# One statistics instruction for two interleaved nodes, and x loaded plainly and added by VectorE

## The edit

The statistics of two nodes are taken by one instruction, which reads the two nodes interleaved (`p n f -> p f n`) and gives its two sets of three numbers (one for the even, one for the odd elements), so that each set belongs to one node; the five small operations that put the two halves of a node together are gone. x is loaded with plain DMAs by SyncE into three buffers in `home`, three tiles ahead, and a `tensor_tensor` of VectorE at the end of `selected` adds it. GpSimd issues the windows alone, and the windows of tile i also wait for `selected(i-3)`.

```diff
+        xt = [home[:, b * TN * D:(b + 1) * TN * D].rearrange("p (n f) -> p n f", f=D) for b in range(3)]
...
-        bn = [prod[:, :, :].rearrange("p n f -> p (n f)")[:, b * TN * 6:(b + 1) * TN * 6].rearrange(
-            "p (n w) -> p n w", w=6) for b in range(2)]
+        BN = 3
+        bn = [prod[:, :, :].rearrange("p n f -> p (n f)")[:, b * TN * 3:(b + 1) * TN * 3].rearrange(
+            "p (q w) -> p q w", w=6) for b in range(BN)]
+
+        def by_node(i, np_, nj):
+            return bn[i % BN][0:np_, 0:nj // 2, :].rearrange("p q (h w) -> p (q h) w", h=2)
...
 # SyncE
+            def x_rows(i):
+                sp.dma_start(part(xt[i % 3], i), tile_rows(x, i)).then_inc(s_x[i % 3], 16)
+
+            sp.wait_ge(s_er, 1)
+            for i in range(3):
+                x_rows(i)
...
             for i in range(TILES + 1):
+                if i + 3 <= TILES:
+                    sp.wait_ge(s_sel, i + 1)
+                    x_rows(i + 3)
                 sp.wait_ge(s_y, i + 1)
                 sp.dma_start(tile_rows(out, i), part(wt[i % WR], i)).then_inc(s_st[i % WR], 16)
...
 # GpSimd
-            def add_nodes(i):
-                pool.wait_ge(s_sel, i + 1)
-                for c in halves_of(i):
-                    gp.dma_start(part(wt[i % WR], i)[:, c, :], tile_rows(x, i)[:, c, :], accum_op=ALU.add
-                                 ).then_inc(s_x[i % 3], 16)
...
+                if i >= 3:
+                    pool.wait_ge(s_sel, i - 2)
                 for q in range(QN) if i < TILES else range(1):
...
-                if i:
-                    add_nodes(i - 1)
-            add_nodes(TILES)
...
 # ScalarE, root(i)
-                deviation(fin[i % 2][0:np_, 0, 0:nj], fin[i % 2][0:np_, 0, 0:nj], eps[0:np_, :]).then_inc(s_sd, 1)
+                deviation(fin[i % 2][0:np_, 0, 0:nj], by_node(i, np_, nj)[:, :, 2], eps[0:np_, :]).then_inc(s_sd, 1)
...
 # VectorE, selected(i)
-                V.copy_predicated(w, along(pnone(i)[0:np_, 0:nj]), over(crow[0:np_, :], nj)).then_inc(s_sel, 1)
+                step(V.copy_predicated(w, along(pnone(i)[0:np_, 0:nj]), over(crow[0:np_, :], nj)))
+                dve.wait_ge(s_x[i % 3], 16 * (i // 3 + 1))
+                V.tensor_tensor(w, w, part(xt[i % 3], i), ALU.add).then_inc(s_sel, 1)
 # VectorE, moments(i)
-                for j in range(nj):
-                    ins = V.bn_stats(b6[:, j, :], y[:, j, :])
-                step(ins)
-                f = fin[i % 2][0:np_, :, 0:nj]
-                V.tensor_tensor(f[:, 3, :], b6[:, :, 1], b6[:, :, 4], ALU.add)
-                V.tensor_tensor(f[:, 4, :], b6[:, :, 2], b6[:, :, 5], ALU.add)
-                step(V.tensor_tensor(f[:, 5, :], b6[:, :, 1], b6[:, :, 4], ALU.subtract))
-                step(V.tensor_tensor(f[:, 5, :], f[:, 5, :], f[:, 5, :], ALU.mult))
-                V.scalar_tensor_tensor(f[:, 0, :], f[:, 5, :], float(D // 4), f[:, 4, :], ALU.mult, ALU.add
-                                       ).then_inc(s_bn, 1)
+                dve.wait_ge(s_sel, i + 1)
+                for q in range(nj // 2):
+                    ins = V.bn_stats(bn[i % BN][0:np_, q, :], y[:, 2 * q:2 * q + 2, :].rearrange("p n f -> p f n"))
+                ins.then_inc(s_bn, 1)
 # VectorE, factors(i)
-                V.scalar_tensor_tensor(f[:, 2, :], f[:, 3, :], -0.5, f[:, 1, :], ALU.mult, ALU.mult).then_inc(s_rb, 1)
+                V.scalar_tensor_tensor(f[:, 2, :], by_node(i, np_, nj)[:, :, 1], -1.0, f[:, 1, :], ALU.mult, ALU.mult
+                                       ).then_inc(s_rb, 1)
```

More of the change, by code:

```diff
@@ L384, in part @@
             return t[0:XP, 0:4, :] if i == TILES else t[:, :, :]
-        def halves_of(i):
-            return cut(TN, 26) if i < TILES else cut(4, 4)
         slot_of = slots[0:NB * SB, :].rearrange("(p k s) f -> k s p f", k=KB, s=SB)
@@ L623, in _ @@
                            qidx[0:np_, i * QN + q:i * QN + q + 1], s_win[i % 3])
-                if i:
-                    add_nodes(i - 1)
-            add_nodes(TILES)
-            for b in range(3):
-                pool.wait_ge(s_x[b], sum(16 * len(halves_of(i)) for i in range(b, TILES + 1, 3)))
         @block.scalar
@@ L1313, in moments @@
                 y = wt[i % WR][0:np_, 0:nj, :]
-                dve.wait_ge(s_x[i % 3], sum(16 * len(halves_of(t)) for t in range(i % 3, i + 1, 3)))
-                b6 = bn[i % 2][0:np_, 0:nj, :]
-                for j in range(nj):
-                    ins = V.bn_stats(b6[:, j, :], y[:, j, :])
-                step(ins)
-                f = fin[i % 2][0:np_, :, 0:nj]
-                V.tensor_tensor(f[:, 3, :], b6[:, :, 1], b6[:, :, 4], ALU.add)
-                V.tensor_tensor(f[:, 4, :], b6[:, :, 2], b6[:, :, 5], ALU.add)
-                step(V.tensor_tensor(f[:, 5, :], b6[:, :, 1], b6[:, :, 4], ALU.subtract))
-                step(V.tensor_tensor(f[:, 5, :], f[:, 5, :], f[:, 5, :], ALU.mult))
-                V.scalar_tensor_tensor(f[:, 0, :], f[:, 5, :], float(D // 4), f[:, 4, :], ALU.mult, ALU.add
-                                       ).then_inc(s_bn, 1)
+                dve.wait_ge(s_sel, i + 1)
+                for q in range(nj // 2):
+                    ins = V.bn_stats(bn[i % BN][0:np_, q, :], y[:, 2 * q:2 * q + 2, :].rearrange("p n f -> p f n"))
+                ins.then_inc(s_bn, 1)
             def factors(i):
```

## The computation

```python
def reference(x, src, dst, edge_attr, W1, W2, att_l, att_r, bias, gamma, beta):
    e = leaky_relu((x * att_r).sum(-1)[dst] + (concat([x[src], edge_attr]) @ W1.T * att_l).sum(-1))
    alpha = segment_softmax(e, dst)
    h = segment_sum((x @ W2.T)[src] * alpha[:, None], dst, N)      # zero rows where no edge ends
    g = layernorm(h + bias) * gamma + beta
    return layernorm(x + g)                                       # the dense pass: every node
```

## Where the time went without the edit

| | before |
|---|---|
| time, median of 3 | 1066.75 us |
| the profiled execution's own time | 1058.87 us |
| its span in the profile | 1057.1 us |
| VectorE busy | 836.5 us (79%) |
| ScalarE busy | 460.6 us (44%) |
| GpSimd busy | 643.2 us (61%) |
| DMA mean over the span | 133 GB/s |

### Profiler output for the unedited kernel

One profiled execution on the slowest core, in us unless ns is written; L12 is line 12 of the kernel. 1 busy time (PEld: TensorE's weight loads), 2 busy tenths in 40 slices (PEclk: granted clock), 3 DMA queues, 4 the chain that ended last, 5 costly groups with the idle time before them and its releaser, 6 DMA issues.

```text
span 1057.1 us, 8201 instructions
## 1 busy us (share of the span) xinstructions
PE 247.1 (23%) x1644; PEld 217.2 (21%) x1644; DVE 836.5 (79%) x2217; ACT 460.6 (44%) x1282; POOL 643.2 (61%) x657
## 2 busy tenths in 40 slices
PE   1031000000128866666666571000000000000000
PEld 0010000000027765666556570000000000000000
DVE  8979999999768999899899864049968787887830
ACT  1200200000006555454454542000687978897898
POOL 4678877776477777777774000677766675767100
PEclk9985555555559988888888855555555555555555
DMA  6634047773213333233332110248799888989813
GB/s 147 204 87 147 17 148 249 229 242 86 62 32 67 77 66 71 64 67 64 65 67 55 38 38 15 54 107 202 181 254 253 232 233 255 243 240 261 208 80 131
DMA packets 89657, 141.03 MB, mean 133 GB/s; under 512 B 64190, under 2 KB 65265, under 8 KB 87490
## 3 DMA queue, kind: packets, MB, share of 16 engines
q0 software_dynamic: 27472, 67.51, 27.7%
q1 hardware_dynamic: 60978, 69.99, 20.7%
q10 hardware_dynamic: 1156, 3.01, 0.9%
HBM read 97.64 MB, written 42.82 MB: 133 GB/s over the span
## 4 chain that ended last, share of the span: by engine, by line
DVE 51%; ACT 13%; PE 10%; POOL 10%; DMA 9%; issue 6%; DVEq 0%; ACTq 0%; POOLq 0%; SPq 0%
ACT xs L769 12%; POOL xs L555 8%; DVE yard L1047 6%; DVE yard L1211 6%; DVE arx L1050 5%; PE psA L838 5%; PE psG L849 3%; DVE prod L1317 3%; DMA out_dram<-xs 3%; DVE prod L1061 2%; DVE yard L1232 2%; DMA xs<-in_x_dram 2%; DVE elb L1064 2%; DVE st L1219 2%; DMA xs<-slot_rows,qidx 2%
## 5 line engine op out<-in xcount | busy, mean ns | idle before, releaser
L596 POOL DMA_INDIRECT xs<-in_x_dram,srcb x392 | 401.6, 1025 | 130.5 <-issue 128.3
L769 ACT ACTIVATE xs<-xs,arx 128x64 f32<-128x64 f32 (+1 forms) x784 | 261.3, 425 | 3.9 <-DVE arx L1332 3.9
L555 POOL DMA_INDIRECT xs<-slot_rows,qidx x196 | 187.8, 958 | 95.1 <-issue 56.6
L838 PE MATMUL psA<-yard,xs 128*65 128x128 f32 x784 | 122.4, 313 | 26.3 <-DVE yard L1211 25.3
L1317 DVE BATCH_NORM_STATS2 prod<-xs 128x6 f32<-128x64 f32 (+1 forms) x784 | 100.7, 208 | 13.2 <-DMA xs<-in_x_dram 13.2
L838 PEld LDWEIGHTS psA<-yard,xs 128*65 128x65 f32 x784 | 103.9, 160 | 35.4 <-DVE yard L1211 32.1
L849 PE MATMUL psG<-w,yard 65*128 65x129 f32 x784 | 109.0, 293 | 0.0
L1211 DVE TENSOR_SCALAR yard<-iota,lrb,wb 128x128 f32<-128x128 f32 x392 | 107.4, 360 | 0.5
L849 PEld LDWEIGHTS psG<-w,yard 65*128 65x128 f32 x784 | 103.0, 209 | 1.0
L1307 DVE COPY_PREDICATED xs<-psT,xs 128x1664 f32<-128x1664 int32 (+1 forms) x16 | 30.3, 1893 | 83.0 <-DMA xs<-slot_rows,qidx 83.0
L709 ACT COPY yard<-psA 65x384 f32<-65x384 f32 x132 | 60.9, 462 | 28.9 <-PE psG L849 21.4
(11 more groups left out here) (241 smaller groups left out, 578.3 us busy)
## 6 DMA issues: line engine op xcount, KB each, us to landing
yard<-in_x_dram SPq DMA_DIRECT2D x30, 832.0 KB, 4.4
xs<-in_x_dram POOLq DMA_DIRECT2D x30, 832.0 KB, 10.7
out_dram<-xs SPq DMA_DIRECT2D x15, 1664.0 KB, 6.4
slot_rows<-yard SPq DMA_DIRECT2D x64, 192.0 KB, 2.3
xs<-in_x_dram,srcb POOLq DMA_INDIRECT x392, 2.6
xs<-slot_rows,qidx POOLq DMA_INDIRECT x196, 4.1
home<-in_edge_attr_dram SPq DMA_DIRECT2D x1, 3072.0 KB
end_rows<-xs SPq DMA_DIRECT2D x2, 392.0 KB
```

The source lines that it names most:

```text
L555: gp.indirect_dma_start(to, None, table, bass.IndirectOffsetOnAxis(ap=numbers, axis=0)).then_inc(s, 16)
L596: gp.indirect_dma_start(xs[:, g % RING, 0:D], None, x[:, :], bass.IndirectOffsetOnAxis(ap=srcb[:, g:g + 1], axis=0)).then_inc(s_gs[c], 16)
L769: ins = A.activation(wt[i % WR][0:np_, j, :], wt[i % WR][0:np_, j, :], ACT.Identity, bias=fin[i % 2][0:np_, 2, j:j + 1], scale=fin[i % 2][ ...
L838: ins = T.matmul(psA[0:E1, u % 2, j * BK:(j + 1) * BK], xs[:, (k * EP + b0 + j) % RING, :], hotw[u % 4][:, j, :], start=True, stop=True)
```

## Expected

A three-tile loop through five buffers, 62.2 us, was taken to bound the dense pass; VectorE 1.0 us more and landing 1.9 us less gave 0.9 us less, 4 to 5 us over about five passes: 1062 us, range 1052 to 1074.

## Timing with the edit

New time over old: 1.0183, so slower.

The changed kernel takes 1084.83 us (median of four runs, 1084.08 to 1087.81) against 1065.39 us before: a ratio of 1.0183, 95% interval 1.0132 to 1.0234. It is slower by some 19 us. The two profiles are further apart than that, 25.0 us, because the profiled execution before (1058.87 us) was faster than the four timed ones (1062.08 to 1067.85 us).

A forecast was written before the change was run, and what follows sets the result against it.

The forecast's parts named there:

- a loop that is 0.9 us shorter: Dense pass, loop of three tiles: VectorE's 1.0 us more against the landing's 1.9 us less, net 0.9 us less a loop.
- 1.0 us more on VectorE: VectorE's part of the loop: addition about 3.65 us more, statistics 1.55 us less, five small operations 1.1 us less.
- 1.9 us less in the landing: Landing of the last window in the loop: from 5.89 us to an estimated 4 us without the adding transfers.
- the issue of the windows: GpSimd's 13 windows in the loop: given no change; only the issue time for the adds was called off the loop.
- What sets the pace: Dense pass: no engine is full; a loop through the five buffers, 62.2 us for three tiles, sets the pace.
- about five passes: Dense pass: 0.9 us less a loop, over about five passes, was to save 4 to 5 us.
- The low landing of 2.8 us: Windows before any add was issued: median landing 2.8 us, set against 5.89 us for the last landing in the loop.
- The rival: Plain loads keep the landing at 5.9 us, or interleaved read slower: 1072 us; slower by over 0.5% had chance 0.25.

## Afterwards

### Why the prediction was wrong

The main cause of the loss is the plain load of x, which SyncE issues right behind each store. Store and load, 3.41 MB, then run beside the last windows (GpSimd's indirect DMAs of table rows) of the tile that the loop waits for. The landing of the last window, the time from its issue until its rows are there, grew from 5.9 to 7.6 us a loop, and where the windows were issued sooner, to 10 us. Leaving these loads out gave back 14.1 us (1084.83 to 1070.70 us), and 26.3 us in a kernel whose addition read its second operand from PSUM (1083.45 to 1057.19 us). With the addition cut into pieces, moving the same loads into GpSimd's stream behind the windows gave back 20.9 us (1089.30 to 1068.40 us). These pairs are from different sessions, between which the kernel before moved by up to 3 us, well under the smallest of these gains.

The prediction added up a loop that is 0.9 us shorter: 1.0 us more on VectorE, 1.9 us less in the landing. The measured loop is 5.0 us longer: 1.1 us on VectorE, 1.7 us more in the landing, and 2.2 us in the issue of the windows, which had no term. Point by point:

- **What sets the pace.** The prediction saw a loop of three tiles through the five buffers, 62.2 us before. That was right: after the change the same links make 67.2 us. It counted about five passes; four repeated loops (755.04 to 1024.00 us after, 747.81 to 998.99 before) make 17.8 of the 25.0 us between the two profiled spans. The first apply begins 7.2 us later. Of these, 2.7 us lie ahead of the dense pass, whose first window starts at 680.4 instead of 677.7 us; the change only put the first three loads of x there. That start lay at 677.7 and 678.0 us in the two kernels without these loads and between 677 and 685 us in the six with them, so what they cost there is not clear. The other 4.5 us, in the tiles before the first repeated loop, were not taken apart; two long windows (3.84 and 4.01 us) lie on the chain there. The loop that the prediction read was not quite every loop: in the first of the four before the change the chain runs through the landing of an adding transfer (13.18 us) and not through that of a window.
- **VectorE.** The prediction had the addition at 3.65 us, the statistics at 5.0 us, the five small operations 1.1 us less, together 1.0 us more a loop. Measured: 3.62, 5.08, 1.1 and 1.1 us more. The statistics half alone made the kernel 14.5 us faster (1062.55 to 1048.06 us), so reading two nodes interleaved cost no more than was estimated from its columns.
- **The landing: the step that failed.** The prediction said that the adding transfers had shared the engines and the software queue with the windows, and that without them the landing would fall from 5.9 to an estimated 4 us. For the median window the landing did fall, from 4.1 to 2.9 us. But the loop waits for the last window of a tile, and its landing rose to 7.6 us. Before, the adds were issued behind that window (913.09, then 914.03 us), and of the large transfers only a store had been issued shortly ahead of it (910.82 us); now a store and a load were (926.24 and 926.62 us, the window at 931.64). The low landing of 2.8 us that the estimate leaned on was that of a stretch with no store and no load at all; with no loads of x but with the stores the last landing was some 5 us, so even without the loads 1.9 us less was too much.
- **GpSimd: a term that was missing.** The prediction counted the windows' issue as unchanged. A window that starts within the addition lasts until 0.8 us after its end, 3.2 to 4.4 us instead of 0.95, and one such window lies on each of the four repeated loops; in the loop that grew from 62.2 to 67.2 us the windows took 2.2 us more. That the addition's second SBUF operand does it is shown by the kernel that read this operand from PSUM: the addition was as long as before, and no window was long. The price is hidden by the load of x: 1.4 us with the loads there, 13.5 us with the loads gone. The Trainium skill, in the page "SBUF — State Buffer", section "Who interferes with whom", says that a VectorE instruction with two SBUF inputs contends with a GpSimd instruction that reads SBUF, and the trace agrees (3.93 against 0.95 us). The same section reports that `tensor_tensor` did not stall software DMAs in a probe; for these indirect DMAs the trace shows that it did, and the measurement decides.
- **The rival.** The prediction's way to a slower end was that the loads, queued with the stores, keep the landing at 5.9 us, for 1072 us. That was the right place and too small: the landing did not stay but grew by 1.7 us, and the 2.2 us of the windows came on top.

With both costs taken away (the second operand from PSUM, x loaded for three tiles only) the kernel took 1057.19 us against 1063.47 us before: 6.3 us less, near the 4 to 5 us that the prediction had added up. That kernel leaves out loads that the change needs, so the agreement is in part luck.

The Trainium skill, in the page "DMA: Bandwidth & Descriptors", section "Queues, rings and completion order", says that each DMA engine takes turns between the queues that have work. That fits the stretch in which SyncE's queue held 61.5% and GpSimd's 28.2% of the engines' time; how the turns are dealt out no run here shows.

What stays open: whether the loads would do no harm from SyncE's queue at another moment of the loop, why the end of a load alone delayed no window (3.0 us), and why the edge stage ended at different times from run to run (677 to 685 us).

### What to carry to other kernels

A transfer taken out of one queue lands in another: before moving a prefetch, look at what the loop waits for at that moment, and put the prefetch behind it, not beside it. The loop waits for the last transfer of a group, so a lower median says little. Two costs in series on one loop can hide each other; take them away one at a time and both together, or the second looks free. Before an elementwise instruction of microseconds is put on VectorE, look at what GpSimd issues meanwhile: keep one operand in PSUM, or cut the instruction into pieces; here that paid only once the loads were out of the way. And measure the halves of a change apart: the statistics alone, with x still added by GpSimd's transfers, made the fastest of all these kernels (1048.06 us).

### What the runs showed of the hardware that was not expected

- An addition of 3.6 us on VectorE with both operands in SBUF held an indirect DMA instruction of GpSimd to its end and 0.8 us beyond (3.2 to 4.4 us instead of 0.95). With the second operand in PSUM, or in 13 pieces of 418 ns, the longest was below 1.2 us. The predicated copies of 2 to 4 us, whose masks lie in PSUM, held nothing in any run.
- The windows landed in 2.8 to 3.0 us (median) alone or beside the end of a load, in some 5 us at the end of a loop beside a store, and in 5.4 us in the median and 7.6 us for the last beside a store with a load right behind it.
- A statistics instruction over two interleaved nodes of 64 elements gave 5.08 us for 26, against 6.57 us for 52 instructions of one node: 195 ns each, against 193 ns estimated from additions of other widths. The stride of 64 elements cost nothing that can be seen; the same 128 columns without a stride were not run.
- In the kernel that had neither the loads of x nor the long windows, a store of 1664 KB landed in 5.3 us in each of the four loops, against 6.3 to 6.8 us in the kernel with the whole change.
